# Four gated mixer layers on one core: one front stage, layer 1's units, and layer 3's routing inside the attention

## The diff under test

- The input, the first normalisation, the transposes, the projections and the softplus become one stage. x arrives in eight blocks; three blocks are normalised ahead of the first projection taken, and the work goes on block by block. The softplus's Abs and Exp run per block, the logarithms after the last block.
- Layer 1's feed-forward part runs on layer 3's unit code (without token weights), which also does the gating, the residual sum, the second normalisation and the transposes of a block while later units run. The stage of its own is gone.
- Layer 3's router matrix is appended to the latent attention's operand weights, so the logits come with the values. The routing's VectorE steps are spread over the slots 1 to 24 of the attention, the weights are transposed in slots 35 and 36, and stored in the same stage. The weights of the first eight units are loaded into the key columns that the attention no longer needs, those of the other nine at the start of the units.

```diff
+def front_stage(nc, on, name, x, dram):
...
+            rows = x.rearrange("(t p) d -> p t d", p=P)
+            for i in range(BLOCKS):
+                sp.dma_start(tiles_of(on.x, i), tiles_of(rows, i)).then_inc(arrived[i], 16)
+                if i == BLOCKS // 2 - 1:
+                    sp.dma_start(w[:, :], dram["w"]).then_inc(S["w"], 16)
+                    sp.dma_start(bias[:, :, :], dram["bias"]).then_inc(S["w"], 16)
...
+            def statistics(i):
+                dve.wait_ge(arrived[i], 16)
+                for t in range(i * TPB, (i + 1) * TPB):
+                    ins = nc.vector.bn_stats(stats[:, t, :], on.x[:, t, :])
+                ins.then_inc(S["stats"], 1)
+                dve.wait_ge(S["stats"], i + 1)
+                for t in range(i * TPB, (i + 1) * TPB):
+                    ins = nc.vector.bn_aggr(mean_var[:, t, :], stats[:, t, :])
+                ins.then_inc(S["aggr"], 1)
...
+            def take(i):
+                if i == 0:
+                    dve.wait_ge(S["w"], 32)
+                for n in (2 * i, 2 * i + 1):
+                    dve.wait_ge(S["prod"], n + 1)
+                    for j, z in enumerate((on.q, on.k, on.v)):
+                        ins = nc.vector.tensor_tensor(z[:, 2 * n:2 * n + 2, :], prod_ps[n % 2][:, :, j, :],
+                                                      bias[:, j:j + 1, :].broadcast_to([P, 2, D]), ALU.add)
+                    ins.then_inc(S["taken"], 1)
+
+            def finish(i):
+                for j, z in enumerate((on.q, on.k)):
+                    dve.wait_ge(S["ln"], 2 * i + j + 1)
+                    nc.vector.scalar_tensor_tensor(tiles_of(z, i), tiles_of(z, i), 0.0, tiles_of(terms[j], i), ALU.max,
+                                                   ALU.add).then_inc(S["done"], 1)
+
+            for i in range(4):
+                statistics(i)
+            shift(0)
+            statistics(4)
+            invert(0)
+            normalise(0)
+            normalise(1)
+            normalise(2)
+            statistics(5)
+            statistics(6)
+            statistics(7)
+            shift(1)
+            normalise(3)
+            take(0)
+            invert(1)
+            for i in range(1, BLOCKS):
+                if i + 3 < BLOCKS:
+                    normalise(i + 3)
+                take(i)
+            for i in range(BLOCKS):
+                finish(i)
+            dve.wait_ge(S["done"], 2 * BLOCKS)
...
+            turn(0)
+            turn(1)
+            for i in range(BLOCKS):
+                if i + 2 < BLOCKS:
+                    turn(i + 2)
+                project(i)
...
+            root(0)
+            copy_xT(0)
+            copy_xT(1)
+            copy_xT(2)
+            root(1)
+            for i in range(BLOCKS):
+                if i + 3 < BLOCKS:
+                    copy_xT(i + 3)
+                exps(i)
+            for i in range(BLOCKS):
+                logs(i)
...
+            sp.dma_start(bias[:, :], route["bias"]).then_inc(R["bias"], 16)
+            sp.wait_ge(S["exp"], 2 * NG * KEYS_DONE)
+            for dst, src in route["early"]:
+                sp.dma_start(dst, src).then_inc(R["early"], 16)
+            for i in range(BLOCKS):
+                sp.wait_ge(R["copied"], i + 1)
+                sp.dma_start(route["rows"][:, i * COLS:(i + 1) * COLS], combT[i % 4][:, :]).then_inc(stored[i % 4], 16)
+            for k in range(4):
+                sp.wait_ge(stored[k], 32)
+            sp.wait_ge(R["early"], 16 * len(route["early"]))
...
+            def turn_weights(i):
+                if i == 0:
+                    pe.wait_ge(R["keep"], 1)
+                    pe.wait_ge(S["topout"], 2 * GROUPS)
+                    pe.wait_ge(S["ntopT"], BATCH)
+                if i >= 4:
+                    pe.wait_ge(R["copied"], i - 3)
+                for t in range(TPB):
+                    ins = nc.tensor.transpose(top_ps[0:experts, i % 4, t * P:(t + 1) * P], keep[:, i * TPB + t, :],
+                                              on.ident[:, :])
+                ins.then_inc(R["turned"], 1)
...
+                if n in (WEIGHTS_AT, WEIGHTS_AT + 1):
+                    for i in range(4):
+                        turn_weights(4 * (n - WEIGHTS_AT) + i)
...
+                if n == 4:
+                    exp_logits()
+                if n in (WEIGHTS_AT, WEIGHTS_AT + 1):
+                    for i in range(4):
+                        copy_weights(4 * (n - WEIGHTS_AT) + i)
...
+            def route_step(n):
+
+                last = wide(most[:, :, top_k - 1])
+                if n == 1:
+                    link(nc.vector.tensor_reduce(col[0][:, :], prob[:, :, :], AX.X, ALU.max))
+                elif n == 2:
+                    nc.vector.tensor_tensor(prob[:, :, :], prob[:, :, :], wide(col[0][:, :]), ALU.subtract)\
+                        .then_inc(R["shifted"], 1)
+                    dve.wait_ge(R["shifted"], 1)
+                elif n == 6:
+                    dve.wait_ge(R["exp"], 1)
+                    link(nc.vector.tensor_reduce(col[0][:, :], prob[:, :, :], AX.X, ALU.add))
+                elif n == 7:
+                    link(nc.vector.reciprocal(col[1][:, :], col[0][:, :]))
+                    each(prob, prob, wide(col[1][:, :]), ALU.mult)
+                elif n == 8:
+                    dve.wait_ge(R["bias"], 16)
+                    each(fixed, prob, bias[:, :].unsqueeze(1).broadcast_to([P, TILES, experts]), ALU.add)
...
+                elif 9 <= n < 13:
+                    for t in range(8 * (n - 9), 8 * (n - 8)):
+                        ins = nc.vector.max(most[:, t, :], fixed[:, t, :])
+                    link(ins)
...
+                elif n == 16:
+                    link(nc.vector.memset(fixed[:, :, :], 1.0))
+                    link(nc.vector.memset(fixed[:, :, 0:1], 0.0))
+                elif n == 17:
+                    link(nc.vector.tensor_tensor_scan(mask[:, :, :].rearrange("p t e -> p (t e)"),
+                                                      fixed[:, :, :].rearrange("p t e -> p (t e)"),
+                                                      equal[:, :, :].rearrange("p t e -> p (t e)"), 0.0, ALU.mult,
+                                                      ALU.add))
...
+                elif n == 24:
+                    nc.vector.tensor_tensor(keep[:, :, :], keep[:, :, :], wide(col[1][:, :]), ALU.mult)\
+                        .then_inc(R["keep"], 1)
+                    dve.wait_ge(R["keep"], 1)
+
             for n in range(SLOTS):
                 if is_group(n, 1):
                     reduce_tops(*group_at(n, 1), 1)
+                route_step(n)
...
-def top_route_stage(nc, on, name, dram, experts, top_k, rows, weights):
...
-def summed_experts_stage(nc, on, name, experts, w_sb, rows, route):
...
+def summed_units_stage(nc, on, name, w_sb, rows=None, route=None, late=None):
...
+            def load_late(q):
+                for dst, src in late[q]:
+                    sp.dma_start(dst, src).then_inc(arrived[q], 16)
+
+            if rows is not None:
+                load(1, 1)
+                load(2, 0)
+                for q in late:
+                    load_late(q)
+                unrolled_pipeline([(lambda n, k: load(n, k) if n > 2 else None, 0)], N)
...
+                if i == 0 and q in arrived:
+                    pe.wait_ge(arrived[q], 16 * len(late[q]))
...
+                if rows is None:
+                    if n >= 3:
+                        dve.wait_ge(S["down"], n - 2)
+                    nc.vector.tensor_tensor(h[n % 3][:, :], up_ps[n % 2][:, :], silu[n % 3][:, :], ALU.mult)\
+                        .then_inc(S["h"], 1)
+                    return
...
+EARLY_UNITS = 8
+
+
+def early_weights(on):
+
+    return {w: on.v[:, j * EARLY_UNITS:(j + 1) * EARLY_UNITS, :] for j, w in enumerate(("gate", "up", "down"))}
+
+
+def early_loads(on, dram):
+
+    loads = []
+    for w, first in early_weights(on).items():
+        loads += [(first[:, 0:1, :], dram[f"shared_{w}"].unsqueeze(1)),
+                  (first[:, 1:, :], dram[f"pair_{w}"][0:EARLY_UNITS - 1, :, :].rearrange("e p f -> p e f"))]
+    return loads
...
+        rest = {w: sb(f"{name}_{w}", [P, units - EARLY_UNITS, P]) for w in ("gate", "up", "down")}
+        w_sb = {w: [first[:, q, :] for q in range(EARLY_UNITS)] + [rest[w][:, q, :] for q in range(units - EARLY_UNITS)]
+                for w, first in early_weights(on).items()}
+        loads = {}
+        for lo, hi in ((EARLY_UNITS, EARLY_UNITS + 3), (EARLY_UNITS + 3, units)):
+            loads[lo] = [(rest[w][:, lo - EARLY_UNITS:hi - EARLY_UNITS, :],
+                          dram[f"pair_{w}"][lo - 1:hi - 1, :, :].rearrange("e p f -> p e f")) for w in w_sb]
+        summed_units_stage(nc, on, f"{name}e", w_sb, rows, route, loads)
...
-        ffn_stage(nc, on, f"{name}e", chunks, w_sb)
+        summed_units_stage(nc, on, f"{name}e", {w: [w_sb[w][:, q, :] for q in range(chunks)] for w in w_sb})
...
```

(168 more changed lines are left out.)

182 lines of the change are left out of this document (61 added, 121 removed).

## The program it belongs to

```
x = L0_attn_x
xn = _layernorm(x)
s = _L0_attn_ref(xn, ...)          # linear attention, 16 heads of 8, softplus of q and k
g = _silu(_L0_ffn_ref(xn, ...))    # silu(xn Wg) * (xn Wu) Wd, hidden 384, int weights / 127
x = x + s * g
xn = _layernorm(x)
...                                # layer 2: softmax attention with rope, experts by centroid
xn = _layernorm(x)
s = _L2_attn_ref(xn, ...)          # latent attention, 8 heads on 2 of keys, causal softmax
g = _silu(_L2_ffn_ref(xn, ...))    # see below
x = x + s * g
...                                # layer 4: channel attention, experts that choose tokens

def _L2_ffn_ref(x, ...):           # E = 32 experts of 64, TOP_K = 6, and one shared of 128
    routing_weights = softmax(x @ router_weight.T)
    _, top_idx = top_k(routing_weights + e_score_bias, 6)
    top_w = take_along_axis(routing_weights, top_idx)
    top_w = top_w / clip(top_w.sum(), 1e-12)
    combine = zeros(T, E).at[token, top_idx].add(top_w)
    hmid = silu(x @ gate) * (x @ up)            # for every expert
    return einsum(hmid @ down, combine) + shared_out
```

## Where the time went without the edit

| | |
|---|---|
| median of 3 runs | 2318.25 us (2318.18 to 2320.49) |
| the profiled execution | 2321.45 us, span 2319.9 us |
| granted TensorE clock, mean | 0.875 of full speed |
| TensorE matmul busy | 1801.5 us, 78% of the span |
| TensorE weight loads | 1282.1 us, 55% |
| VectorE busy | 1191.1 us, 51% |
| ScalarE busy | 818.7 us, 35% |
| GpSimd busy | 501.3 us, 22% |

### Profiler output for the unedited kernel

The page is one execution under the profiler, slowest core; times in us unless marked ns, Lnnn a source line. Parts: engine busy times, 40 slices in busy tenths (PEclk is TensorE's granted clock), DMA queues, the critical chain, the costliest instruction groups (busy, mean ns, idle before and its releaser), DMA issues. The chain is left out here.

```text
span 2319.9 us, 46571 instructions
## 1 busy us (share of the span) xinstructions
PE 1801.5 (78%) x18942; PEld 1282.1 (55%) x18942; DVE 1191.1 (51%) x2617; ACT 818.7 (35%) x1432; POOL 501.3 (22%) x547
## 2 busy tenths in 40 slices
PE   5489864799997687078997699999837887579884
PEld 2367442677775577056775366666526666345552
DVE  5455368577764200524552555555567664463333
ACT  1544224255552033123442222332325565142221
POOL 0122026133330633500000000000001111016883
PEclk9699887599995599588998799999969999689997
DMA  1000000000002355100002232222210000224554
GB/s 43 3 3 3 11 0 4 3 3 2 3 2 93 103 152 147 36 20 2 3 3 60 59 95 92 91 96 92 68 38 2 1 2 2 49 66 109 104 119 103
DMA packets 100086, 109.51 MB, mean 47 GB/s; under 512 B 19880, under 2 KB 67504, under 8 KB 99760
## 3 DMA queue, kind: packets, MB, share of 16 engines
q1 hardware_dynamic: 82736, 80.93, 11.3%
q0 software_dynamic: 17152, 25.75, 5.2%
HBM read 84.87 MB, written 21.77 MB: 46 GB/s over the span
## 5 line engine op out<-in xcount | busy, mean ns | idle before, releaser
L2655 DVE TENSOR_TENSOR f2e_prod<-f2e_upp,f2e_silu 128x512 f32<-128x512 f32 x136 | 94.0, 691 | 172.1 <-PE f2e_upp L2590 159.2
L2600 PEld LDWEIGHTS f2e_downp<-f_down,f2e_h 128*128 128x128 f32 x1088 | 142.6, 191 | 64.8 <-issue 61.9
L2628 ACT ACTIVATE f2e_silu<-f2e_gatep 128x512 f32<-128x512 f32 x136 | 81.2, 597 | 255.1 <-PE f2e_gatep L2586 255.1
L1586 DVE TENSOR_REDUCE a_tops<-a_top 128x6 f32<-128x768 f32 x128 | 122.3, 955 | 71.6 <-PE a_top L1399 71.6
L2586 PE MATMUL f2e_gatep<-xnT_sb,f_gate 128*128 128x512 f32 x272 | 141.7, 603 | 3.1 <-PEq L69 3.1
L2600 PE MATMUL f2e_downp<-f_down,f2e_h 128*128 128x128 f32 x1088 | 143.3, 275 | 0.5 <-DVE f2e_h L2666 0.5
L1475 ACT ACTIVATE a_probs<-a_score 128x768 f32<-128x768 f32 x128 | 103.8, 811 | 112.1 <-PE a_score L1389 112.1
L1714 POOL MEMSET a_one_of<- 128x128 f32 x1 | 0.2, 204 | 649.1 <-POOLq L69 649.1
L2590 PE MATMUL f2e_upp<-xnT_sb,f_up 128*128 128x512 f32 x272 | 139.9, 596 | 0.0
L1533 POOL TENSOR_SCALAR_AFFINE_SELECT a_probs<-a_probs 128x512 f32<-128x512 f32 x128 | 81.2, 635 | 220.0 <-ACT a_probs L1475 220.0
L1363 PE MATMUL a_score<-a_qkT,a_kM 32*128 32x256 f32 x512 | 95.0, 448 | 17.6 <-ACT a_probs L1475 17.5
(11 more groups left out here) (513 smaller groups left out, 4646.1 us busy)
## 6 DMA issues: line engine op xcount, KB each, us to landing
f2e_weight<-f_rows SPq DMA_DIRECT2D x256, 128.0 KB, 2.9
f3e_w_gate<-in_f_gate SPq DMA_DIRECT2D x16, 256.0 KB
f3e_w_up<-in_f_up SPq DMA_DIRECT2D x16, 256.0 KB
f3e_w_down<-in_f_down SPq DMA_DIRECT2D x16, 256.0 KB
f1e_x<-f_sorted_x SPq DMA_DIRECT2D x24, 128.0 KB, 2.4
f_sorted_y<-f1e_y SPq DMA_DIRECT2D x24, 128.0 KB, 1.8
f_w<-in_f_w SPq DMA_DIRECT2D x1, 2048.0 KB, 7.9
f_sorted_x<-xn_sb SPq DMA_DIRECT2D x1, 2048.0 KB
```

The lines of the kernel that those rows point to most:

```text
L1586: nc.vector.tensor_reduce(tops[:, :, lo:lo + 2].rearrange("p a c -> p c a"), banks.rearrange("p c (a k) -> p c a k", k=P), AX.X, ALU.max)\
L2600: ins = nc.tensor.matmul(down_ps[i % 2][:, t, :], h[n % 3][:, t * P:(t + 1) * P], w_sb["down"][:, q, :], start=(q == 0 and t == 0), stop=( ...
L2628: nc.scalar.activation(silu[n % 3][:, :], gate_ps[n % 2][:, :], ACT.Silu).then_inc(S["silu"], 1)
L2655: nc.vector.tensor_tensor(prod[n % 2][:, :], up_ps[n % 2][:, :], silu[n % 3][:, :], ALU.mult)\
```

## Measured

Faster: a run takes 3.8% less time than it did.

The changed kernel takes 2230.43 us (median of 4 runs, 2223.75 to 2235.57) against 2318.22 us: ratio 0.962, 95% interval 0.9588 to 0.9651. The profiled execution took 2226.88 us, span 2225.2 us, at a mean granted clock of 0.892 (0.875 before).

What follows compares the result with a forecast made beforehand. The prediction took three serial stretches where TensorE waits as the bound: front 35, layer 1's normalisation 10 and routing 43 sum to 88 us saved, from 2318 to 2230 us, with 2212 to 2254 eight times in ten.

Steps and rivals of the forecast that it cites:

- The front: Start to linear attention: with blocks arriving singly VectorE becomes the limit, attention starts near 55 us instead of 90.48, 35 us saved.
- layer 1's units: Layer 1's gated normalisation done per block under the units instead of as its own stage: 10 us saved.
- Its whole work: VectorE in the front: about 17 us of statistics and normalising, 18 of taking projections, 9 of finishing.
- The routing inside the attention: Latent attention: 27 us of routing over 24 slots fit in idle VectorE time; of 54 us, 43 saved.
- 11 us of losses: Routing: 3 us for slipped reductions and operand copies, 5 for weights at the tail, 3 for stage start with late weights.
- the tail: Latent attention's end: 5 us left for turning and storing the routing weights.
- The stage start and the late weights: Start of layer 3's units after the routing: 3 us left for a stage start with late weights.
- the chain: Layer 1's units, after the blocks: a 10 us chain for the last block.
- the 9 of the estimate: Layer 1's units: 9 us per block rather than 7.8, with VectorE work and two ScalarE table loads per block.
- The other side: Routing steps stall TensorE in 39 slots, units stall on table loads, eating all 88 us: 2325 us; unlikely, slower 0.02.

## Review

### Why the prediction was right, and where its terms were off

The main cause of the gain is that three stretches in which TensorE waited for a serial chain are gone or shorter, the largest of them the routing: 54.0 us between the latent attention's last store and the first expert product became 1.4 us, at a price of about 5 us in the attention and 1 in the units behind it. The front gave 33.3 us and layer 1's units 6.7. Together 86.1 us in the first profile and 84.4 in a second one (32.6 + 6.5 + 52.6 - 5.0 - 2.3); the time fell from 2318.22 to 2230.43 us, 87.8 us, and the forecast was 88 us to 2230. That the two agree so closely is luck: the front gave 1.7 us less than reckoned, the units 3.3 less and the routing 3 more, and stretches that the change does not touch moved as well, so that the spans of the two profiles are 94.7 and 78.1 us below that of the kernel before. Each part put alone into the kernel before bears this out: the front's stage had the same length there (57.2 us, whole kernel 2291.28 against 2323.98), the units theirs (93.8 us, 2316.13), and the routing its own (1.4 us, 2271.01).

- **The front** was to save 35 us, with VectorE as its limit and the linear attention starting near 55 us. It started at 57.2, 33.3 us earlier. VectorE is the limit up to the last projection taken: it is busy 35.1 of the 38.3 us from its first statistics to there, and with the input in one transfer, which started its statistics 7.1 us later, the attention came 6.2 us later. Its whole work came out as reckoned, 44.8 us against 44. What was put too low is the waiting behind the last projection taken: there VectorE stands 4.19 us until ScalarE's first logarithms are done, and only then come its 9.7 us of finishing.
- **The routing inside the attention** was to fit in VectorE's idle time and to save 43 us after 11 us of losses. It fits: where the steps run, VectorE is busy 74.22 of 104 us instead of 54.76, and TensorE loses 1.1% of its products. The losses are 7.9 us in the first profile instead of 11: the attention grew by 5.3 us, the units by 1.2, and 1.4 are left between the stages, so the saving is 46 us. Part of even that is not the routing's: three kernels whose attention was left as it was took 250.1 to 250.6 us for it, against 247.3 in the profile before, and four profiles with the routing inside took 251.1 to 252.6. The term that was put too high is the tail, 5 us for turning and storing the weights: from the start of the last softmax step to the last copy of the attention it took 14.9 us, against 14.2 to 14.3 in those three kernels and 13.3 before. The stage start and the late weights came to 1.4 + 1.2 us where 3 were counted; among it is one wait for token weights issued behind the late weights, in which VectorE stood 3.06 us and TensorE 1.99 (VectorE 4.4 to 4.5 us in the three other profiles with late weights, none in the kernel before).
- **Layer 1's units** were to save 10 us, at 9 us per block and a chain of 10 us for the last block. The two figures give 82 us to the last copy of a transposed block, against 95.9 before (253.4 to 349.3), which would have been 14 us saved and not 10; it took 88.9 (220.15 to 309.0). The step that failed is the chain. To the end of the last up product the eight blocks took 70.1 us, 8.8 each, near what was reckoned. But then 18.8 us pass to the last copy, where 10 were counted: in the program the turn lags ten units and its copy eleven, and with three units to a block this leaves four blocks to be turned after the last product, the first three turns 4.6 us apart; the last down products stand in TensorE's order behind the first of them. With the square root left out, and with it ScalarE's table loads, the turns stood just as far apart and 17.3 us passed, so the loads are not what makes this tail long; another lag was not tried. With 17 units to a block, in layer 3, the same lags leave one.
- In the steady state a block takes 9.92 us, above the 9 of the estimate, while the first blocks, which have nothing lagging behind them, take less. The reason for the 9.92 was named rightly, ScalarE's two table loads per block: with the square root left out, and with it both loads, a block took 8.39 us and the whole stretch 86.6 instead of 93.8 us. By the Trainium skill, page "ScalarE: Activation LUTs", section "What ACT_TABLE_LOAD costs", a load takes about 1283 ns and a further 1380 ns of draining. The 1.28 us are in this trace; the draining is not, since the load started 0.02 us after the activation before it had ended (268.05) and the root followed 0.02 us behind the load, so the measured times stand here. The measured price is 1.53 us per block for two loads, less than their own 2.56; nearly all of it is the 1.44 us that TensorE stands before each turn, and without the loads it does not.
- **Clock.** The forecast had no term for it, and none was needed for the change; but it moves the time by more than the smallest part saved. Layer 2's attention, untouched, took 367.2 us in one execution of the changed kernel and 379.0 in another. Some 9 of the 11.8 us lie at its end, where TensorE was at half clock (1.2 GHz) in the slower one, and 3 at its start. The same kernel's time lay between 2223.75 and 2243.47 us. The range of 2212 to 2254 us held every run of it, but in a second set of runs the median was 2238.84, 78 us below the kernel before of that set (2317.08).
- **The other side**, that steps between the reductions and table loads would eat all 88 us, was rightly held unlikely: the first cost about 2 us, judged by the three kernels with the attention left as it was, and the second some 7 us, by which layer 1's units were shorter with the square root left out.

### What to carry to other kernels

A chain on one engine that stands alone between two stages can be spread over the idle slots of the stage ahead of it, if its inputs are there early; check in that stage's windows that the engine has the time (here VectorE was busy 20.81 of 40 us before the change) and price it at the stage's boundary. A pipeline's lags are counted in units, so reusing it with fewer units per block leaves more blocks in the tail: reckon the tail as the lag divided by the units per block, rounded up, times what one block takes there by itself (here 10 by 3, so four blocks, most of them 4.6 us apart). When parts of some ten us are to be told apart in a kernel whose runs differ by as much, compare the lengths of stages, and look whether an untouched stage moved as well.

### What was not expected of the hardware

The granted clock at one and the same place of a program differed between executions. At the end of layer 2's attention it was 0.50 for 17.2 us in which TensorE was busy for 16.06, after 50 us at 0.96 with 45.78 busy; in another execution it stayed at 1.00 up to that point and was 0.81 in the 17.2 us behind it, which end the stretch there. At the attention's start it was 0.50 over 50 us against 0.59. The end is worth some 9 us and the start 3. By the Trainium skill, page "TensorE: Matmul & The Clock Gate", Part 1, section "What's actually happening", the number of slow products at a kernel's start varies between its runs, and that ramp costs below one per cent of a typical span. The difference here, 11.8 us or 0.5% of the span, comes from deep inside the kernel. What makes the clock fall in one execution and not in another stays open; it was not tried.
